# Two attention layers on eight cores: fewer products of ones, maximum tiles dealt anew, four transposed maxima copied by VectorE

**Profiler page.** How to read it: one execution, slowest core, us unless ns; L and a number is a source line. 1 busy time by engine, 2 the same in 40 slices (tenths; PEclk the granted TensorE clock), 3 DMA queues, 4 the chain that set the end, 5 groups by cost and what they waited for, 6 DMA issues and landing times.

```text
span 261.7 us, 6823 instructions; the slowest of 8 cores (258.3 to 261.7 us)
## 1 busy us (share of the span) xinstructions
PE 236.5 (90%) x2088; PEld 143.4 (55%) x2088; DVE 202.5 (77%) x386; ACT 166.7 (64%) x213; POOL 80.6 (31%) x83
## 2 busy tenths in 40 slices
PE   5699998899999999979879989979999999999884
PEld 5565675565555555646655555645645445555442
DVE  4577879678779899899777899899879889886033
ACT  2553339676777676488546757578767577568970
POOL 8290596585229970142201000052141000100100
PEclk9999999999999999999988999999999999999999
DMA  5795069400664800000202000000022001010001
GB/s 129 243 240 103 1 147 245 96 13 11 194 132 105 186 19 5 2 14 5 71 23 63 23 4 20 4 12 9 12 84 71 4 12 24 3 54 22 21 24 40
DMA packets 11193, 16.28 MB, mean 62 GB/s; under 512 B 4296, under 2 KB 7688, under 8 KB 11160
## 3 DMA queue, kind: packets, MB, share of 16 engines
q1 hardware_dynamic: 10092, 13.15, 20.2%
q0 software_dynamic: 624, 1.64, 2.0%
q10 hardware_dynamic: 444, 1.06, 1.2%
HBM read 4.79 MB, written 0.52 MB: 20 GB/s over the span
## 4 chain that ended last, share of the span: by engine, by line
PE 66%; issue 9%; DMA 9%; DVE 9%; ACT 4%; POOL 1%; DVEq 1%; ACTq 0%; POOLq 0%; SPq 0%
PE ring L696 21%; PE po L825 20%; PE ps L802 10%; DVE negmax L1073 6%; PE ps L637 4%; DMA late<-w_qkv 4%; DMA q_stack<-q_split_next 3%; PE ring L657 3%; PE ring L645 3%; ACT probs L1004 2%; DMA q_stack<-q_split 1%; PE ps L728 1%; PE ring L673 1%; PE ring L704 1%; DVE nm_parts L1054 1%
## 5 line engine op out<-in xcount | busy, mean ns | idle before, releaser
L1073 DVE TENSOR_REDUCE negmax<-ring 128x1 f32<-128x512 f32 x256 | 162.3, 683 | 22.5 <-PE ring L696 20.9
L1004 ACT ACTIVATE probs<-ps 128x1024 f32<-128x1024 f32 x128 | 128.3, 1024 | 47.9 <-PE ps L802 47.1
L696 PE MATMUL ring<-k_stack,q_stack 64*128 64x512 f32 x256 | 94.9, 466 | 9.7 <-DVE negmax L1073 4.6
L802 PE MATMUL ps<-q_stack,k_stack 64*128 64x256 f32 x512 | 81.6, 307 | 2.5 <-ACT probs L1004 1.8
L696 PEld LDWEIGHTS ring<-k_stack,q_stack 64*128 64x128 f32 x256 | 41.9, 185 | 55.2 <-issue 53.2
L802 PEld LDWEIGHTS ps<-q_stack,k_stack 64*128 64x128 f32 x512 | 57.2, 186 | 9.9 <-issue 8.3
L825 PE MATMUL po<-probs,vx 128*32 128x256 f32 x768 | 55.6, 392 | 0.9 <-ACT o_raw L970 0.8
L825 PEld LDWEIGHTS po<-probs,vx 128*32 128x32 f32 x768 | 18.8, 109 | 17.4 <-issue 6.5
L1351 POOL TENSOR_TENSOR attn<-attn,dens 128x256 f32<-128x256 f32 x5 | 3.7, 731 | 64.4 <-DMA dens<-dinv 64.4
L825 PE MATMUL po<-probs,k_split 128*32 128x256 f32 x256 | 18.6, 388 | 0.0
L1285 POOL TENSOR_TENSOR rstd<-var,mhalf 128x2 f32<-128x2 f32 x4 | 2.9, 714 | 45.0 <-DVE var L1033 45.0
(11 more groups left out here) (129 smaller groups left out, 216.5 us busy)
## 6 DMA issues: line engine op xcount, KB each, us to landing
k_stack<-k_split SPq DMA_DIRECT2D x12, 256.0 KB, 4.1
k_stack<-k_split_next SPq DMA_DIRECT2D x9, 256.0 KB, 4.7
q_stack<-q_split SPq DMA_DIRECT2D x9, 128.0 KB, 2.4
attn<-o_raw SPq DMA_DIRECT2D x15, 64.0 KB, 2.0
q_stack<-q_split_next POOLq DMA_DIRECT2D x3, 256.0 KB, 6.8
q_stack<-q_split POOLq DMA_DIRECT2D x6, 128.0 KB, 2.4
dens<-dinv SPq DMA_DIRECT2D x20, 32.0 KB
probs<-ctxT SPq DMA_DIRECT2D x1, 512.0 KB, 6.2
```

The costliest lines, as they stand in the source:

```text
L696: mm = nc.tensor.matmul(dst, q_stack[lane, 2 * g + j, at:at + P], k_stack[l][lane, 2 * g + j, BANK * kh:BANK * kh + BANK], start=True, sto ...
L802: mm = nc.tensor.matmul(ps[:, s % 2, i, HQ * j:HQ * j + HQ], k_stack[l][lane, 2 * g + j, P * kb:P * kb + P], q_stack[lane, 2 * g + j, HQ * ...
L1004: nc.scalar.activation(probs[:, s % PROBS, :], ps[:, s % 2].rearrange("p i n -> p (i n)"), ACT.Exp, scale=SCALE).then_inc(probs_ready, 1)
L1073: nc.vector.tensor_reduce(negmax[:, G % 2, kh, col:col + 1], src, AX.X, ALU.max, negate=True).then_inc(vector_emptied, 1)
```

**Timings so far.**

| | before |
|---|---|
| median of 3 runs | 263.59 us (263.06 to 265.01) |
| the profiled execution's own time | 263.48 us |
| its span, slowest of 8 cores | 261.7 us (258.3 to 261.7) |
| TensorE (PE) busy | 236.5 us, 90% |
| VectorE (DVE) busy | 202.5 us, 77% |
| ScalarE (ACT) busy | 166.7 us, 64% |
| GpSimd (POOL) busy | 80.6 us, 31% |
| share of TensorE in the chain that ended last | 66% |
| mean granted TensorE clock of the cores | 0.980 to 1.000 |

**Task.**

```python
# x (8, 512, 256), ctx (8, 1024, 256), 16 heads of 16
def layer0(x, ctx):
    q, k, v = x @ Wq.T + bq, ctx @ Wk.T + bk, ctx @ Wv.T + bv
    out = softmax(q @ k.T / 4) @ v                  # for each head
    return layernorm(out @ Wo.T + bo + x) * gamma + beta
def layer1(x, ctx):
    xn = layernorm(x) * gamma + beta
    t = lambda W: clip(round(W / (mean(abs(W)) + 1e-5)), -1, 1) * mean(abs(W))
    q, k, v = xn @ t(Wq).T + bq, ctx @ t(Wk).T + bk, ctx @ t(Wv).T + bv
    return x + softmax(q @ k.T / 4) @ v @ t(Wo).T + bo
```

**Patch.** Twelve products of ones ahead of TensorE's items go (all of `BUSY_BEFORE`; the one of `BUSY_PLACED` stays), and the warming at the start has ten in place of eight. `TILES_OF`, `AHEAD`, `BEFORE_VALUES` and `VALUES_TAKEN` are dealt anew, and side items move by some steps. VectorE in place of ScalarE copies the transposed maxima of groups 2, 4, 9 and 15 and the value tile `('v', 1, 0)`.

```diff
-WARMING = 8
+WARMING = 10
-BETWEEN = ((4, ('sq1',)), (4, ('sk', 1, 0)), (7, ('sk', 1, 1)), ...
+BETWEEN = ((4, ('sq1',)), (4, ('sk', 1, 1)), (7, ('sk', 1, 0)), ...
-MAXT_LEAD = (3, 3, 3, 3, 3, 3, 5, 3, 4, 3, 3, 3, 3, 3, 3)
+MAXT_LEAD = (3, 3, 3, 3, 3, 3, 5, 3, 4, 4, 3, 3, 3, 3, 3)
-AHEAD = '22211240222112222221122222211222222112102121122221211222402112222221122222201422222112222221122222211222202112322221101223211222'
+AHEAD = '22211240222112222221122222211222222112102121122221211222402112222221102222201442222112222221122222211222202110322221101223221222'
-BEFORE_VALUES = '02022222240222200202222202022222040232220212221202022222020122220202222202022222000222220202222202022222020222120202222202012222'
+BEFORE_VALUES = '22122222241222202212222222122222241222222211222222120222221122212212222222122222201220222212222222122222221222222212222222112222'
-VALUES_TAKEN = '00020202020202020211111111111111110202020202020202020202020202020202020202021111112011111111111111111111111102020202020202020202'
+VALUES_TAKEN = '00020202020202020211102111111111111102020202020202020202020202020202020202022011112011111111111111111111111102020202020202020202'
-BUSY_BEFORE = {('xnT', 1): 1, ('q1', 1): 2, ('sq0',): 1, ('max', 0, 0, 0, 1, 0): 4, ('q0', 0): 2, ('xnT', 0): 1, ('sk', 0, 1): 1}
+BUSY_BEFORE = {}
-TILES_OF = ("04031222402314222311223224031223",
-            "22230132201412241324131133130424",
-            "14021122104320242212004123240341",
-            "31402224023313230410000000020000")
+TILES_OF = ("04031223411322222213221413140132",
+            "24230122311302241324131133130423",
+            "14030032102430242222004223240231",
+            "32402224023213230330000100100000")
-GAM_STEP = 5
-K1_STEPS = (10, 12, 16, 20)
+GAM_STEP = 7
+K1_STEPS = (11, 12, 16, 20)
-QUANT_STEPS = (0, 9, 27, 27)
-BO_STEPS = (16, 83)
-RES_STEP = 11
-ADD_STEPS = (27, 30, 83, 90)
+QUANT_STEPS = (3, 14, 27, 30)
+BO_STEPS = (14, 85)
+RES_STEP = 13
+ADD_STEPS = (29, 31, 85, 87)
-COMPACT_SOON = (3, 4, 6)
-COMPACT_INVERT, COMPACT_SPREAD, COMPACT_DIVIDE = (5, 6, 13)
-INVERT_AFTER = {(0, 1): (3, 4, 5, 6), (1, 1): (4, 4, 5, 6), (3, 1): (-9, -4, -4, -4)}
-DIVIDE_AFTER = {(0, 1): (6, 7), (1, 1): (6, 7), (3, 1): (-3, -1)}
+COMPACT_SOON = (6, 3, 3)
+COMPACT_INVERT, COMPACT_SPREAD, COMPACT_DIVIDE = (5, 6, 16)
+INVERT_AFTER = {(0, 1): (4, 5, 5, 6), (1, 1): (4, 4, 5, 6), (3, 1): (-9, -5, -5, -4)}
+DIVIDE_AFTER = {(0, 1): (6, 7), (1, 1): (6, 6), (3, 1): (-4, -3)}
-TURN, SPLIT_X1, PROJECT_Q1, SPLIT_Q1, STACK_Q1 = (15, 16, 17, 18, 17)
+TURN, SPLIT_X1, PROJECT_Q1, SPLIT_Q1, STACK_Q1 = (15, 16, 17, 18, 18)
-AFTER_TILES = {('xnT', 0), ('o', 1, 1), ('k', 1, 0, 1), ('o', 2, 1), ('k', 1, 1, 0), ('xnT', 1), ('o', 2, 0), ('o', 0, 1), ('q1', 1), ('bo', 0)}
+AFTER_TILES = {('o', 0, 1), ('q1', 1), ('v', 0, 3), ('xnT', 1), ('k', 1, 0, 0), ('q1', 0), ('xnT', 0), ('o', 1, 1), ('o', 2, 1)}
-TO_VECTOR = {('v', 1, 1), ('v', 1, 3)}
+TO_VECTOR = {('v', 1, 1), ('maxT', 4), ('v', 1, 0), ('v', 1, 3), ('maxT', 2), ('maxT', 9), ('maxT', 15)}
```

More of the change, by code:

```diff
@@ L59 @@
 FIRST_TILES = 24
-BETWEEN = ((4, ('sq1',)), (4, ('sk', 1, 0)), (7, ('sk', 1, 1)), (8, ('k', 0, 1, 0)), (11, ('q0', 1)), (14, ('v', 0, 0)), (16, ('k', 0, 1, 1)), (17, ('maxT', 0)), (19, ('v', 0, 1)), (22, ('v', 0, 2)))
+BETWEEN = ((4, ('sq1',)), (4, ('sk', 1, 1)), (7, ('sk', 1, 0)), (8, ('k', 0, 1, 0)), (11, ('q0', 1)), (14, ('v', 0, 0)), (16, ('k', 0, 1, 1)), (17, ('maxT', 0)), (19, ('v', 0, 1)), (22, ('v', 0, 2)))
 V0_STEP = 5
-MAXT_LEAD = (3, 3, 3, 3, 3, 3, 5, 3, 4, 3, 3, 3, 3, 3, 3)
-AHEAD = '22211240222112222221122222211222222112102121122221211222402112222221122222201422222112222221122222211222202112322221101223211222'
+MAXT_LEAD = (3, 3, 3, 3, 3, 3, 5, 3, 4, 4, 3, 3, 3, 3, 3)
```

**Effect.** The edit cost 2.1% of the run time.

The changed kernel took 269.71 us (median of 5 runs, 267.55 to 274.03), against 263.30 us for the kernel before in the same comparison: a ratio of 1.0211, 95% interval 1.0141 to 1.0281. It is slower. The run at 274.03 us was disturbed, as cores 4 to 7 stood near 0.90 of the clock; the ratio leaves it out.

A forecast was written before the change was run, and what follows sets the result against it. TensorE was taken to bound the kernel, busy for 236.5 of 261.7 us. The terms summed as 263.6 - 1.0 (ones) - 0.4 (last copy) + 0.5 (other copies) - 0.7 (deal) = 262.0 us, range 259.0 to 265.2 us.

The forecast's parts named there:

- The new deal of tiles: Maximum tiles move by a step or two, nearly same total per unit, aimed at TensorE's 4.6 us of waits: 0.7 us gained.
- Dropping the ones: Twelve products of ones removed, two places on the chain of waits (18.94 and 184.61 us): 1.0 us gained for both.
- its 1.73 us: Claimed upper bound on the gain from removing ones on the chain: places of 1.09 and 0.64 us.
- VectorE's copy of the last transposed maxima: Last copy leaves ScalarE for VectorE, which has little left to do; TensorE's transfer wait was 0.5 us: 0.4 us back.
- the other copies: Three other transposed maxima and a value tile load VectorE where it is 88% busy: 0.5 us lost.
- The other side: Longer TensorE idle gaps lower the clock: two more 6 us stretches cost some 3.4 us, giving 266.5 us; slower by over 1%: 0.15.

**Why the prediction was wrong.**

Forecast were 262.0 us and a gain of 1.6 us; measured were 269.71 us and a ratio of 1.0211 (1.0141 to 1.0281). The main cause is the new order of work, the deal of maximum tiles together with the places of the side items. With the products of ones put back, the changed kernel still took 1.0% more than the kernel before (0.44 to 1.58%), and the deal alone, put into the kernel before, cost 0.8% (0.45 to 1.16%). Part of it is plain waiting: TensorE, busy for 90% of the span, waits longer, and a core that kept the full clock took 213.6 us from the first to the last exponential, in place of 211.6 to 212.1. The second cause is TensorE's clock, which fell more often. The missing products of ones are one reason for that, and a wait of 1.23 us that the new order brings is another: at 90 us a small split of the maxima takes VectorE 1.26 us in place of 0.16, beside a product of GpSimd, and TensorE waits for it.

- The new deal of tiles was to gain 0.7 us, since it aims at the waits for maxima. This is the step that failed first. Totals per unit tell nothing of which wait a moved tile meets, and the forecast put the waits that the new order brings at nothing. With the deal alone, TensorE waited 11.4 us ahead of maximum tiles in place of 8.2, and a core at full clock took 214.8 to 215.0 us from the first to the last exponential: some 3 us more, of which about 2 us are added idle time of TensorE (16.7 to 17.2 us in place of 14.5 to 15.3). In the whole change, with the side items moved as well, the waits ahead of maximum tiles are no longer than before (7.6 us), but those for the maxima have not fallen either (4.9 us in place of 4.3 to 4.6), and 3.5 us of new waits stand ahead of other items: the transposes of the maxima (3.7 us in place of 2.4 to 2.6) and the second layer's projections, the transposes of its normalised rows and the bias products (2.4 us in all, in place of 0.1). Waits ahead of the scores fell by 1.0 us, and 1.5 to 2.0 us of loss are left.

- Dropping the ones was to gain 1.0 us, as two pieces of them lay on the chain of waits. Wrong in sign, as far as the runs tell. The pieces went (1.09 and 0.64 us, and four smaller ones of 1.32 us that the forecast left out, so that its 1.73 us were no bound), but the ones had kept TensorE at work ahead of its waits. With the ones alone taken out, the mean clock of all cores fell from 0.989 to 0.982; the time rose by 0.36% (-0.04 to 0.76%), not clear of no change. With the ones alone put back into the changed kernel, the mean clock rose from 0.981 to 0.986 and the loss went from 2.1% to 1.0%, with intervals that overlap a little. On the slowest core of the profile after, the clock was 0.50 from 22 to 30 us, a projection of six matmuls took 2.93 us in place of 1.66, and the first exponential started at 42.9 us, where no core was later than 39.3 us before. "TensorE: Matmul & The Clock Gate" of the Trainium skill, in the section "What's actually happening" of Part 1, says that the clock is throttled by default and that activity releases it, with levels of 1.2 and 2.4 GHz. The trace agrees in part: on that core the clock fell to the lower level at 20.6 us, behind 2.6 us in which TensorE was busy for 1.67 us, where the eight cores before were busy for 2.21 to 2.60 us and kept the full clock; but another core of the same execution, busy for 1.70 us there, kept it too.

- VectorE's copy of the last transposed maxima was to give back 0.4 us, and the other copies to lose 0.5 us. The first is right in mechanism: TensorE's wait for the last placed maxima, 0.5 us before, is gone after, and came back with the copies on ScalarE again. The loss is not shown. With the copies put back, TensorE's waits for maxima hardly moved (4.8 us against 4.9 us on cores at full clock). Such cores took 0.4 to 0.6 us less between the exponentials, but they were also free of the long split of the maxima and its wait, which alone can make that much. The whole kernel took 268.30 us, no clear difference.

- The other side, more stretches at a low clock, was put at 266.5 us. The mechanism came, and the time went past it, because the new order costs time by itself too. (The figure does not follow from its own terms: 3.4 us make 265.4 on top of the 262.0 forecast, and 267.0 on top of 263.6.) On the slowest core of the compared runs the mean time at half clock (twice the missing share of the clock times the span) went from 9.4 to 17.3 us, and that core's mean span from 262.5 to 267.3 us; with the ones put back it was 11.0 us and 265.3 us. By these means the ones make 2.0 of the 4.8 us in the changed kernel, and the rest of the change 2.8. Taken in the other order, the ones alone cost 1.1 us (263.6 us). But with GpSimd's quantization and additions at their old steps, and the ones still missing, the two were 10.8 us and 265.5 us as well, with 1.1% of loss left. That run took away a wait of 1.23 us at 90 us: on six of the 22 profiled cores that had this wait the clock fell right behind it, and on none of the 42 that did not.

What stays open: the parts do not add up. Alone in the kernel before, the ones, the deal and the side items make 0.36, 0.80 and 0.28%, of which the deal's interval alone lies clear of no change. In the changed kernel, putting back the ones, GpSimd's steps or the copies leaves 1.0, 1.1 or 1.3% of the 2.1%. The intervals are too wide to split the 2.1% further, and the changed kernel was measured apart from the others. The deal and the side items together, without the copies, were not tried, nor which of the moved tiles make the waits.

**What to carry to other kernels.**

A deal of work among engines that are 90% busy has no sign of its own: judge it by each wait that a moved item meets, on a core whose clock was steady, and not by totals. A deal and the places of the other items belong together: on a core at full clock the same deal cost some 3 us among the old places, and the whole change 1.5 to 2.0 us. Before useless work is taken out ahead of waits, look at whether it holds the clock up; its place on the chain is the least that it does. With the time set by the slowest of eight cores, a few more falls of the clock spread over the cores cost more than their mean shows: here the mean core took 3.1 us longer, the slowest 4.8 us.

**What the runs showed of the hardware.**

- A VectorE product of 8 columns, which mostly takes 0.16 us, took 1.26 us beside a GpSimd product of two SBUF operands that had started 0.02 us earlier, and ended with it. With GpSimd's product ended 0.11 us ahead of it, it took 0.16 us. "SBUF — State Buffer" of the Trainium skill, section "SBUF: two separate sides", says that VectorE and GpSimd share a pair of ports under an exclusive lock that also stops a VectorE instruction with two SBUF inputs. The rows agree: the whole length of GpSimd's product is waited for, and since TensorE transposes this tile next, it waited 1.23 us. The place decides the cost: the kernel before had such a product of 0.97 us too, behind which TensorE waited no more than 0.3 us.
- Time at half clock has no fixed price. In the kernel before, cores with one fall of the same length between the first and the last exponential took 0.4 and 1.0 us (falls at 114 us), 1.0 us (at 42 us) and 2.3 us (at 136 us) more than the fastest core's 211.6 us; cores at full clock differed by 0.5 us there. In the changed kernel such cores took 1.4 us (at 121 us), 1.9 us (at 138 us) and 2.3 us (at 94 us) more than the 213.6 us of the one without.
